# First layer norm from a channels-first input, inverse softmax sums spread through device memory

### Which function is being tuned?

```python
mod = (silu(c) @ wmod).reshape(8, 6, 1, 512)       # c 8 x 512: shifts s, scales c, gates g (a and b)
sa, ca, ga, sb, cb, gb = (mod[:, i] for i in range(6))   # |ga|, |gb| are raised to at least 0.25
h = layernorm(x) * (1 + ca) + sa                   # x: 8 x 2048 x 512, float32
q, k, v = heads(split(h @ w_qkv.T, 3))             # 16 heads of 32
# causal attention over a window of 256 keys and the first 16 positions
o = softmax(masked(q @ k.T / sqrt(32))) @ v
x = x + ga * (o @ w_out.T)
h = layernorm(x) * (1 + cb) + sb
s = h @ Win + bin                                  # 64 columns
g = einsum('btmh,mh->btm', relu(s[..., None] * W1 + b1), W2) + b2    # 16 hidden values for each column
return x + gb * (g @ Wout + bout)
```

### Which lines change?

The input comes a second time from the host with channels first (`x_t`). SyncE loads a chunk of it into `xt`, GpSimd makes two figures for each row (the inverse deviation, and its product with the mean), SyncE writes them to device memory and reads them back to all partitions (`spread`), VectorE multiplies and subtracts (`Z0` to `Z3`), and ScalarE applies shift and scale (`M0`, `M1`). The normalization `X1` and the eight transposes `T1a` and `T1b` go; statistics and Newton steps stay. The inverse sums of each eight heads are written to device memory by head and read back by four broadcast loads into `rts`; the repeating copy and two transposes for each eight heads go, and ScalarE's copy from the transposes' bank has 128 columns, not 384. With the dense list shorter, the slots of some pieces move.

```diff
 DENSE = [("OP0", 4, 86), ("QK0", 8, 43), ("G", 1, 53), ("QK1", 8, 43), ("DN0", 1, 86), ("OP1", 4, 86), ("DN1", 1, 86),
          ("V1", 4, 86), ("QK2", 8, 43), ("T2a", 1, 44), ("QK3", 8, 43), ("T2b", 1, 44), ("V2", 4, 86),
-         ("T1a", 1, 44), ("UP", 4, 43), ("T1b", 1, 44)]
+         ("UP", 4, 43)]
...
-    return {0: 44, 1: 103 + (33 if i % 8 == 1 else 195), 2: 44, 3: 0}[i % 4]
+    return {0: 44, 1: 103 + (11 if i % 8 == 1 else 195), 2: 44, 3: 0}[i % 4]
...
-                     *((RELU_AT[j], f"U{j}") for j in range(8)))
+                     *((RELU_AT[j], f"U{j}") for j in range(8)), *((30 + h, f"M{h}") for h in range(2)))
...
-                     (END["OP1"] + 5, "X2"), (END["OP1"] + 7, "LN1"), (END["T2b"] + 1, "X1"),
+                     (END["OP1"] + 5, "X2"), (END["OP1"] + 7, "LN1"), *((26 + j, f"Z{j}") for j in range(4)),
...
+            def spread_inverse(s, q):
+
+                inverted, written = sp.to_reg(s.n(QUADS, q + 1 + CREDIT_RR)), sp.to_reg(s.n(16 * QUADS, 16 * q + 16))
+                sp.wait_ge(rr_ready, inverted)
+                with nc.allow_non_contiguous_dma("a figure for each of eight heads"):
+                    sp.dma_start(scr_r[q % 2, :, :].rearrange("h t -> t h"), rinv[:, q % 2, :]).then_inc(rr_out, 16)
+                sp.wait_ge(rr_out, written)
+                for j in range(4):
+                    row = scr_r[q % 2, :, :].rearrange("(g j) t -> j g t", j=4)[j:j + 1, :, :]
+                    sp.dma_start(rts[j * DH:(j + 1) * DH, q % 2, :, :], row.to_broadcast([DH, 2, P])).then_inc(rts_in, 16)
...
+                sp.wait_ge(ht_ready, staged)
+                sp.dma_start(xt[:, :, :], x_t[bass.ds(ahead2, 1), :, :, :].rearrange("c p k n -> p (c k) n")).then_inc(xt_loaded, 16)
...
+                spread_inverse(s, 0)
...
+                spread_inverse(s, 1)
                 sp.wait_ge(add_done, summed)
...
                 sp.dma_start(x2[:, s.k, :, :], x_rows[bass.ds(rows0, CH), :].rearrange("(t p) d -> p t d", p=P)).then_inc(res_loaded[s.k], 16)
+                spread_inverse(s, 2)
+
+                sp.wait_ge(scaled, turned)
+                with nc.allow_non_contiguous_dma("a kilobyte for each of two figures"):
+                    sp.dma_start(scr_s.rearrange("v t p -> p v t"), scale2[:, :, :]).then_inc(scale_out, 16)
+                sp.wait_ge(scale_out, chained)
+                row = scr_s.rearrange("v t p -> (v t p)").rearrange("(o n) -> o n", o=1)
+                sp.dma_start(spread[:, :, :].rearrange("p v n -> p (v n)"), row.to_broadcast([P, 2 * CH])).then_inc(spread_in, 16)
+
+                spread_inverse(s, 3)
...
+            def deviations(s):
+
+                wait_apart(pool, (ln_pool, norm_val((s, 3), LN_POOL, LN_POOL)))
+                pool.tensor_copy(scale2[:, 0, :], rs[:, 6, :])
+                pool.tensor_tensor(scale2[:, 1, :], mv[:, :, 0], rs[:, 6, :], ALU.mult).then_inc(scaled, 1)
...
-                act.activation(tails[:, :], pt_bank[:, 0:3 * P], ACT.Copy).then_inc(pt_free, 1)
+                act.wait_ge(pv_ready, s.n(QUADS, m + CREDIT_PV))
+                act.activation(tails[:, :], pt_bank[:, 0:P], ACT.Copy).then_inc(pt_free, 1)
...
+                elif name[0] == "M":
+                    half, d_col = int(name[1]), act.snap(s.d_col())
+                    wait_apart(act, (z_done, s.n(4, 3 + half)))
+                    for kd in range(2 * half, 2 * half + 2):
+                        ins = act.activation(ht[:, s.k, kd, :], xt[:, kd, :], ACT.Identity,
+                                             bias=modt[:, SA, kd, bass.ds(d_col, 1)], scale=modt[:, CA, kd, bass.ds(d_col, 1)])
+                    if half:
+                        ins.then_inc(ht_ready, 1)
...
-                dve.wait_ge(pt_ready, s.turn("P", q) + 1)
-                dve.reciprocal(rinv[:, :], sums[:, tile, h:h + 8]).then_inc(rr_ready, 1)
-                dve.wait_ge(rr_ready, s.n(2 * QUADS, 2 * q + 1 + CREDIT_RR))
-                dve.tensor_copy(rrep[:, :, :], rinv[:, :].unsqueeze(2).to_broadcast([P, 8, DH])).then_inc(rr_ready, 1)
+                dve.reciprocal(rinv[:, q % 2, :], sums[:, tile, h:h + 8]).then_inc(rr_ready, 1)
...
+                dve.wait_ge(rts_in, s.n(64 * QUADS, 64 * m) + CREDIT_IN)
                 dve.wait_ge(pv_ready, s.n(QUADS, m + 1 + CREDIT_PV))
                 dve.tensor_tensor(ot[:, tile, 2 * half:2 * half + 2, :].rearrange("p g n -> p (g n)"),
-                                  pv_bank[:, half * 2 * P:(half + 1) * 2 * P], tails[:, P:3 * P], ALU.mult).then_inc(o_ready, 1)
+                                  pv_bank[:, half * 2 * P:(half + 1) * 2 * P],
+                                  rts[:, (m + 1) % 2, :, :].rearrange("p g n -> p (g n)"), ALU.mult).then_inc(o_ready, 1)
...
-                elif name == "X1":
-                    normalized((s, 3), xin[:, s.k, :, :], s.ready("T2b"))
+                elif name[0] == "Z":
+                    which, half = divmod(int(name[1]), 2)
+                    if which == 0:
+                        dve.wait_ge(xt_loaded, s.n(16, 16))
+                        dve.wait_ge(spread_in, s.n(16, 16))
+                    else:
+                        dve.wait_ge(z_done, s.n(4, 1 + half))
+                    part = xt[:, 2 * half:2 * half + 2, :]
+                    dve.tensor_tensor(part, part, spread[:, which, :].unsqueeze(1).to_broadcast([P, 2, CH]),
+                                      (ALU.mult, ALU.subtract)[which]).then_inc(z_done, 1)
...
-                pe.transpose(pt_bank[:, 0:P], ppack[:, :, :].rearrange("p h k -> p (h k)"), ident[:, :])
-                for g in range(2):
-                    ins = pe.transpose(pt_bank[:, (1 + g) * P:(2 + g) * P],
-                                       rrep[:, 4 * g:4 * g + 4, :].rearrange("p h d -> p (h d)"), ident[:, :])
+                ins = pe.transpose(pt_bank[:, 0:P], ppack[:, :, :].rearrange("p h k -> p (h k)"), ident[:, :])
                 ins.then_inc(pt_ready, 1)
...
                     if name == "QK0":
-                        pe.wait_ge(*s.taken("T1b", 1))
+                        pe.wait_ge(ht_ready, s.n(1, 0) + CREDIT_H)
```

More of the change, by code:

```diff
@@ L85, with attention_block @@
 PER_TURN = len(TURNS)
-CREDIT_T, CREDIT_O, CREDIT_RR, CREDIT_PV, CREDIT_SEL, CREDIT_PACK, CREDIT_ADD, CREDIT_G = 1, 1, 1, 1, 1, 1, 2, 16
+CREDIT_T, CREDIT_O, CREDIT_RR, CREDIT_PV, CREDIT_SEL, CREDIT_PACK, CREDIT_ADD, CREDIT_G, CREDIT_H, CREDIT_IN = 1, 1, 1, 1, 1, 1, 2, 16, 1, 16
 LN_DVE, LN_POOL = 8, 12
-def attention_block(nc, x, w_qkv_t, w_out_t, win, bin_, w1, b1, w2, b2, wout, bout, c_t, wmod, out):
+def attention_block(nc, x, x_t, w_qkv_t, w_out_t, win, bin_, w1, b1, w2, b2, wout, bout, c_t, wmod, out):
     NB, S, D = x.shape
@@ L139, in attention_block @@
         tmp = sb("tmp", [P, 2, D])
+        xt = sb("xt", [P, KD, CH])
+        scale2 = sb("scale2", [P, 2, 2])
+        spread = sb("spread", [P, 2, CH])
         xn = sb("xn", [P, 2, D])
@@ L158, in attention_block @@
         pts = sb("pts", [P, HEADS, 3, P])
-        tails = sb("tails", [P, 3 * P])
+        tails = sb("tails", [P, P])
         negm = sb("negm", [P, 2, HEADS])
         sums = sb("sums", [P, 2, HEADS])
-        rinv = sb("rinv", [P, 8])
-        rrep = sb("rrep", [P, 8, DH])
+        rinv = sb("rinv", [P, 2, 8])
+        rts = sb("rts", [P, 2, 2, P])
         ot = sb("ot", [P, 2, G, P])
@@ L169, in attention_block @@
         cs = sb("cs", [P, 4, KD * NB])
+        scr_s = nc.dram_tensor("scr_s", (2, 2, P), F32)
+        scr_r = nc.dram_tensor("scr_r", (2, 8, P), F32)
         scr_g = nc.dram_tensor("scr_g", (NB, 2, D), F32)
@@ L188, in attention_block @@
         keys_moved, prefix_moved = sem("keys_moved"), sem("prefix_moved")
+        xt_loaded, scale_out, spread_in = sem("xt_loaded"), sem("scale_out"), sem("spread_in")
+        scaled, z_done, ht_ready = sem("scaled"), sem("z_done"), sem("ht_ready")
         ln_dve, ln_pool, xn_ready = sem("ln_dve"), sem("ln_pool"), sem("xn_ready")
@@ L194, in attention_block @@
         pack_done, rr_ready, pv_ready, o_ready = sem("pack_done"), sem("rr_ready"), sem("pv_ready"), sem("o_ready")
+        rr_out, rts_in = sem("rr_out"), sem("rts_in")
         add_done, relu_ready, acc_done = sem("add_done"), sem("relu_ready"), sem("acc_done")
@@ L358, in step @@
                 scored = value(s.n(GROUPS, 1))
-                normalized = value(s.n(4, 2))
+                normalized = value(s.n(2, 4))
+                staged, turned, chained = value(s.n(1, 0) + CREDIT_H), value(s.n(1, 1)), value(s.n(16, 16))
+                ahead2 = sp.snap((s.p * 2 + (s.k + 2)) % NC)
                 rows2 = sp.snap((s.p * 2 + (s.k + 2)) % NC * CH)
@@ L400, in _ @@
             sp.wait_ge(keys_moved, 16 * NC)
+            sp.wait_ge(rts_in, 64 * QUADS * NC + CREDIT_IN)
+            sp.wait_ge(xt_loaded, 16 * NC)
+            sp.wait_ge(spread_in, 16 * NC)
             sp.wait_ge(prefix_moved, 16 * NB)
@@ L503, in step @@
                             norm((s, 3 if name == "LN1" else 2))
```

(33 more changed lines are left out.)

### What does the profiler show before the change?

The page is one execution under the profiler, slowest core; times in us unless marked ns, Lnnn a source line. Parts: engine busy times, 40 slices in busy tenths (PEclk is TensorE's granted clock), DMA queues, the critical chain, the costliest instruction groups (busy, mean ns, idle before and its releaser), DMA issues.

```text
span 3995.2 us, 128731 instructions
## 1 busy us (share of the span) xinstructions
PE 3745.4 (94%) x45177; PEld 2455.0 (61%) x45177; DVE 2342.6 (59%) x7641; ACT 2432.2 (61%) x6842; POOL 1466.9 (37%) x4039
## 2 busy tenths in 40 slices
PE   8999999999999999999999999999999999999997
PEld 6666656666666666656656666666666666566664
DVE  4655655565565665656656555655656655565564
ACT  2666656666666666666666566665666666566564
POOL 3343433333333333333433333333333334334342
PEclk9999999999999999999999999999999999999998
DMA  4111111101111111101011111111111011111110
GB/s 148 44 33 34 44 40 34 45 34 34 51 34 34 38 34 45 37 31 44 34 40 44 34 34 50 34 34 45 33 40 44 31 37 34 43 41 34 34 44 22
DMA packets 103441, 162.03 MB, mean 41 GB/s; under 512 B 14081, under 2 KB 46849, under 8 KB 102738
## 3 DMA queue, kind: packets, MB, share of 16 engines
q1 hardware_dynamic: 102738, 153.05, 11.3%
HBM read 84.31 MB, written 34.64 MB: 30 GB/s over the span
## 4 chain that ended last, share of the span: by engine, by line
PE 80%; issue 9%; DVE 6%; ACT 4%; DVEq 0%; POOL 0%; ACTq 0%; DMA 0%; POOLq 0%; SPq 0%
PE d_bank L906 15%; PE d_bank L910 12%; PE pt_bank L990 11%; PE d_bank L914 11%; PE s_bank L938 9%; PE pv_bank L1019 8%; PE d_bank L917 3%; PE d_bank L924 3%; PE d_bank L899 3%; PE pv_bank L1022 2%; ACT probs L549 2%; DVE acc L789 2%; PE pt_bank L1000 1%; PE pt_bank L998 1%; ACT h2t L527 1%
## 5 line engine op out<-in xcount | busy, mean ns | idle before, releaser
L612 ACT ACTIVATE pts<-pt_bank 128x512 f32<-128x512 f32 (+1 forms) x1024 | 595.3, 581 | 1248.6 <-PE pt_bank L990 1226.3
L906 PE MATMUL d_bank<-ht,wqkv 128*128 128x256 f32 x4160 | 1047.6, 385 | 71.2 <-ACT qt L537 69.9
L549 ACT ACTIVATE probs<-probs,negm 128x272 f32<-128x272 f32 (+1 forms) x2050 | 1035.7, 507 | 38.7 <-DVE negm L756 37.0
L482 POOL TENSOR_SCALAR_AFFINE_SELECT pts<-pts 128x256 f32<-128x256 f32 x896 | 366.0, 408 | 1874.4 <-ACT pts L612 1874.4
L906 PEld LDWEIGHTS d_bank<-ht,wqkv 128*128 128x128 f32 x4160 | 741.8, 191 | 291.6 <-issue 122.4
L738 DVE COPY_PREDICATED s_bank<-beyond,s_bank 128x512 f32<-128x512 int8 x448 | 311.8, 696 | 954.5 <-PE s_bank L938 954.1
L756 DVE CUSTOM_DVE_ANT_0 probs<-s_bank,mask_none 128x272 f32<-128x272 f32 x1664 | 684.1, 434 | 78.7 <-issue 21.8
L990 PE MATMUL pt_bank<-ident,probs 128*128 128x128 f32 x3968 | 624.2, 279 | 75.7 <-ACT probs L549 42.3
L990 PEld LDWEIGHTS pt_bank<-ident,probs 128*128 128x128 f32 x3968 | 460.5, 141 | 359.1 <-issue 295.7
L484 POOL TENSOR_SCALAR_AFFINE_SELECT pts<-pts 128x256 f32<-128x256 f32 x1024 | 433.5, 423 | 282.0 <-ACT pts L612 282.0
L910 PE MATMUL d_bank<-wqkv,ht 128*128 128x512 f32 x1032 | 524.8, 611 | 0.8
(11 more groups left out here) (100 smaller groups left out, 3800.8 us busy)
## 6 DMA issues: line engine op xcount, KB each, us to landing
xin<-in_x SPq DMA_DIRECT2D x66, 512.0 KB, 4.4
x<-in_x SPq DMA_DIRECT2D x66, 512.0 KB, 3.6
out<-x SPq DMA_DIRECT2D x66, 512.0 KB, 2.8
kw<-kw SPq DMA_DIRECT2D x64, 512.0 KB, 3.5
gab<-scr_g SPq DMA_DIRECT2D x8, 512.0 KB, 4.9
wqkv<-in_w_qkv_t SPq DMA_DIRECT2D x1, 3072.0 KB, 19.5
wo<-in_wmod SPq DMA_DIRECT2D x1, 1024.0 KB, 5.7
x<-in_wmod SPq DMA_DIRECT2D x1, 1024.0 KB, 7.8
```

The costliest lines, as they stand in the source:

```text
L482: pool.affine_select(out=pair[:, :, FAR, :], in_=pair[:, :, DIAG, :], compare_op=ALU.is_ge, fill=0.0, base=-1, pattern=[[0, 2], [-1, P]], ...
L549: act.activation(probs[:, h, lo:KEPT], probs[:, h, lo:KEPT], ACT.Exp, scale=-1.0, bias=negm[:, tile, h:h + 1], accum_out=sums[:, tile, h:h ...
L612: act.activation(pts[:, h:h + 2, lo:3, :], pt_bank[:, :].rearrange("p (a b n) -> p a b n", a=2, b=2)[:, :, lo - 1:2, :], ACT.Copy).then_in ...
L906: return pe.matmul(bk[:, gi * CH:(gi + 1) * CH], wqkv[:, k, col:col + P], ht[:, par, k, :], start=k == 0, stop=k == KD - 1)
```

### How fast was the old version?

| | before |
|---|---|
| time, median of 3 runs | 3994.96 us (3994.75 to 4002.93) |
| profiled execution, its own time | 3997.03 us |
| its span | 3995.2 us |
| granted TensorE clock, mean | 0.991 |
| TensorE matmuls, busy | 3745.4 us (94%) |
| TensorE weight loads, busy | 2455.0 us (61%) |
| VectorE, busy | 2342.6 us (59%) |
| ScalarE, busy | 2432.2 us (61%) |
| GpSimd, busy | 1466.9 us (37%) |
| chain that ended last | TensorE 80%, issue 9%, VectorE 6%, ScalarE 4% |

### What was expected?

TensorE was taken to set the pace (busy 94%): a 2.5 us stall less 1.76 us of transposes adds 0.8 us a chunk, about 50 us in all, giving 4045 us, between 3920 and 4180.

### Did it help?

The kernel now needs 40.2% more time.

| | before | after |
|---|---|---|
| time, median of 4 runs | 3995.99 us | 5603.18 us |
| ratio, 95% interval | | 1.4017 [1.3988, 1.4046] |
| span of the profiled execution | 3995.2 us | 5593.3 us |
| granted TensorE clock, mean | 0.991 | 0.873 |
| TensorE matmuls, busy | 3745.4 us | 3883.1 us |

The change costs 1607 us, 25 us a chunk. TensorE's idle time grew by 1460 us and its busy time by 138 us, although it has 16 transposes a chunk fewer.

The account below looks back on a forecast made before the run.

Parts of the forecast that it names:

- The direction and the mechanism: Whole kernel: slower at 0.60 (faster 0.34, same 0.06), since added latency outweighs the removed transposes, 0.8 us a chunk.
- chain of latency through device memory: Norm's statistics to VectorE: GpSimd ends at 2054.9, SyncE stores and loads, first new VectorE operation starts at about 2060.4.
- two row maxima of a group undone: VectorE, in order, waits before them; two operations and two maxima end near 2062.6, TensorE needs them at 2059.9.
- the length of the trip: GpSimd's figures to VectorE's start: store 1.9 us, load 3.3 us as an estimate, hand-overs 0.3 us.
- The stall of TensorE: Before the scores: some 3.3 us in a batch's first chunk, 2.5 us in others; about 0.6 us if transfers land quickly.
- The queue was taken as free: SyncE's store of the norm's figures was counted from GpSimd's end at 2054.9, with no wait for earlier transfers.
- the stores of 1024 four-byte pieces: Inverse sums, each quarter of the heads, same queue: if they hold up the chain, far slower is possible; no size given.
- The worth of the transposes: TensorE's path: sixteen transposes fewer at 0.11 us each, 1.76 us a chunk, 113 us over 64 chunks.

### Why was the prediction wrong?

The kernel became 1607 us slower because it writes its figures to device memory in scattered pieces of four bytes, and such a store is reported as landed only after 8 to 10 us. With nothing changed but the layout of these stores, so that each partition's figures stand side by side (which leaves out the turning of the figures, so that this kernel measures and does not repair), the kernel took 4212 us in place of 5603: 1391 of the 1607 us are theirs.

- **The direction and the mechanism were right.** It was forecast that a chain of latency through device memory reaches VectorE, that VectorE meets it with two row maxima of a group undone, and that TensorE waits for these before its scores. The chunk read shows this chain: VectorE's first multiplication starts at 2990.25, its last row maximum of the group ends at 2992.26, TensorE's scores start at 2992.36.
- **The failed step is the length of the trip.** From GpSimd's figures to VectorE's start 5.5 us were forecast: 0.3 us for hand-overs, 1.9 us for the store and 3.3 us for the load. It was 23.9 us in the chunk read and 22.2 us on average. The store was put at 1.9 us after a transfer of 512 pieces, but those were pieces of 32 bytes read from device memory, not of four bytes written to it. It took 8.9 us. The load took 4.9, not 3.3 us. The stall of TensorE, forecast as 2.5 us, became 18.6 us in the chunk read and 16.1 us on average. With the side-by-side stores the trip took 5.5 us on average, as forecast, and TensorE stood 2.0 us a chunk before its scores (126 us in all).
- **The queue was taken as free.** In the chunk read SyncE came to the norm's store 10.1 us after the figures were ready, since it had first to wait for the store of the third quarter's inverse sums. With the norm's transfers put ahead of it, the kernel took 5189 us, 414 us less. The prediction named the stores of 1024 four-byte pieces as a danger and gave it no term in the sum and no place in the range.
- **The clock was left out.** TensorE is granted 0.50 (1.2 GHz) in the stall and works its first 4.5 us after it at 0.54. The kernel with quick stores runs the same matmuls in 3672.7 us of busy time, the change in 3883.1: about 210 us of the loss go with the lower clock. The Trainium skill, "TensorE: Matmul & The Clock Gate", section "HAM oscillation — how this bites in real kernels", tells of a kernel whose TensorE starts each piece of work at the low clock after it has waited for a transfer; the trace agrees, with 0.54 after a wait of 18.6 us in place of 1.00 before it.
- **A scattered store also costs where its figures are hardly waited for.** With the inverse sums alone sent through device memory, about 15 us ahead of their use, VectorE waited for them for 44.5 us in all, and the kernel took 4348 us; with side-by-side stores 4073 us. The 275 us between them go, for the most part, with waits of VectorE and ScalarE for signals of TensorE (253 us on the two engines): with scattered stores these signals came up to 5.9 us after the end of the matmuls, with side-by-side stores at most 0.3 us. Most of these waits end within 1 us of a store's landing. TensorE lost another 53 us waiting for copies that stood behind a store on SyncE's queue. Transfers that bring the engines' instructions are slower too: the same 318 packets of the second instruction queue took 0.6% of 16 engines over 5593 us in the change, 0.2% over 4200 us with side-by-side stores, about 1.7 and 0.4 us for each packet. In the waits for late signals the two engines did not stand for their instructions, since they started as the signals came; why the signals come late was not shown.
- **The worth of the transposes was about right, and the moved pieces had no term.** Sixteen transposes were put at 113 us by 0.11 us each. TensorE's dense matrix products are spread over the slots of a chunk by a table of weights. With the inverse sums alone sent through device memory (eight transposes fewer), side-by-side stores and every dense piece in its old slot, the kernel took 3925 us, 72 us less than before (0.9816 [0.98, 0.9833]), 0.14 us for each transpose if all of it is put down to them. With the pieces moved by the change's new weight the same kernel took 4073 us, so that the move costs 148 us, twice the gain. The kernel with both halves and quick stores had the forecast trip and still took 4212 us, above the range of 3920 to 4180. In it waits for a bank that ScalarE still reads (136 us, before none) and more waits for probabilities (131 us, before 42 us) look like the same kind of loss; with the layer norm's half alone, its old weight kept, they are there too (108 and 131 us), so that they seem to come with the input's transposes leaving the list. That was not tried by itself.

What makes four-byte stores land so late was not taken apart: side by side, the pieces are larger, fewer and no longer scattered. The number alone does not explain it, since 512 pieces held SyncE for 8.9 us and 1024 pieces for 10.1 us. The Trainium skill, "DMA: Bandwidth & Descriptors", section "Anatomy of one DMA — SWDGE (gpsimd) path", says of transfers that GpSimd issues that their fixed time is mostly the receipt of the write, which may be surprisingly long where device memory is written; it puts that time at about 2 us. Here SyncE issues, and the trace agrees with the kind and not with the size: the packets of a scattered store were worked off within 1 us and it landed 7 us later, so the time was not in moving the pieces; with 32 bytes a piece the whole store took 1.4 us. The same page of the Trainium skill, section "Rules for kernel authors", says to rearrange a transfer so that its last dimension is contiguous, since otherwise each element gets a descriptor of its own; the trace agrees, with 1040 packets for one store of 4 KB.

### What carries over to other kernels?

In this kernel the scatter of a transpose through device memory was put into four-byte writes, and these were the costly part; whether a scatter on the load's side is cheaper was not tried. Price a store by a transfer of the same direction and piece size, and where the trace has none, treat its length as unknown and widen the range. Count from the moment at which the issuing queue is free, not from that at which the data are ready. In a kernel whose pieces are spread over slots by weights, see where the pieces come to stand when work is taken out, and move them as a change of its own: here that separated a gain of 72 us (in a kernel that leaves out the turning of its figures) from a loss of 148 us.

### What did the runs show of the hardware?

- A store of 1024 four-byte pieces to device memory kept the DMA engines busy for less than 1 us and landed 9.0 us after its issue; one of 512 four-byte pieces landed after 9.2 us; in pieces of 32 bytes, 128 of them, the larger one landed after 1.4 us.
- In the kernel with the stores of 1024 four-byte pieces TensorE's signals to VectorE and ScalarE came up to 5.9 us after the end of its matmuls, and the two engines stood for up to 6.9 us, often until the store landed (2080.07 and 2080.09, the load behind the store issued at 2080.24). With side-by-side stores, and with a store of 512 four-byte pieces alone, no signal for scores came more than 0.3 us after the end.
